# Layer 0 of a two-layer model on eight cores: where the second turn, the spread, the own queries and the denominators stand in four engines' orders

## The chip, the cores and the metric

One Trainium2 chip, all eight of its cores, each running the same program of 9,549 instructions on the whole of layer 0 and on its own 256 of the 2,048 rows in layer 1. The time is device microseconds of the slowest core. TensorE (PE) has two clock levels of its own, 1.2 and 2.4 GHz; the profile gives the granted clock as a share of 2.4 GHz.

## The reference, cut to what matters

Input: 2,048 rows of 256, fp32. Two layers, each an attention and a feed-forward on the same normed rows. Only layer 0 is touched.

```python
xn = layernorm(x)
# layer 0: linear attention with 16 heads of 16, and a gated feed-forward with 2:4 sparsity
q, k, v = heads(xn @ q_w.T + q_b), heads(xn @ k_w.T + k_b), heads(xn @ v_w.T + v_b)
qp, kp = elu(q) + 1, elu(k) + 1
kv = einsum('bhsd,bhse->bhde', kp, v)
z = einsum('bhsd,bhd->bhs', qp, kp.sum(axis=2))
attn = einsum('bhsd,bhde->bhse', qp, kv) / (z + 1e-6)
h = silu(xn @ w_gate) * (xn @ w_up)             # 1,024 wide
h_sparse = the two of every four of h with the largest magnitude
x = x + attn_out @ o_w.T + o_b + h_sparse @ w_down
xn = layernorm(x)                               # layer 1 reads this
x = x + causal_attention(xn) + mixture_of_experts(xn)
```

## The kernel before, in words

Every product of two fp32 matrices is made of three TensorE matmuls over a high and a low part of each operand (`PARTS`): ScalarE (ACT) makes the high part by a copy into the round type, VectorE (DVE) or GpSimd (POOL) the low part by subtracting it. Work is ordered by hand: each engine runs one list of calls in order, and semaphores tie them.

Layer 0 (`layer0`) takes the rows in four chunks of 512 (`NCH` = 4, `L` = 3 is the last). First all chunks are normed, turned (`turn`), and their queries and keys are made and summed (`key_token_sum`, `key_sum`). `key_sums` on GpSimd adds the key features of the chunks; `values` and `outer_weights` fold the value and output weights into one matrix `mo`; `denominators` makes z, whose RECIPROCAL on VectorE gives `zr`, and `spread(n)` hands it to the rows.

Then the feed-forward: `gate_up(n, i)` with i = 0 to 7 is a unit of twelve 128x512 matmuls. ScalarE's `silu` and VectorE's `member` (a product, L880) take it out of PSUM; `magnitude` (ScalarE), `compare` (L885), `count` (L896, L899), `keep` (L905), `kept_hi` (ScalarE, L623) and `kept_lo` (L913) do the sparsity of four units at a time, and `down(n, s)` (L401) multiplies half a chunk's kept values (48 matmuls into PSUM banks 0 and 1). `project(n)` (L414) adds the attention to the same banks, from what `divide` (L918) and `divided_lo` (L922) made. `second_sums` (L928) and `second_scale` take the chunk out and norm it for layer 1, `second_normed` (ACT L634, four tiles) applies the norm, `second_turn` (L476) turns the rows, `turned_hi`/`turned_lo` (L639, L940) split them, and `second_queries` (L489), `query_hi`/`query_lo` (L945) make this core's own queries. `key_fold(n, s)` (L501) multiplies them with the key weights, which `key_weights_hi`/`key_weights_lo` split.

All of gate, spread, turn, query and key share three pairs of PSUM banks in the order of the list `uses`: a use takes the pair of the one three places before it and waits (`bank_free`) until that one has been read out. So a gate unit waits for `member` three uses back. The SyncE queue (SP) issues `own_rows(n)`, four transfers of this core's rows of a chunk after `second_sums(n)`, and all raise one semaphore `own_in`; `second_normed(n)` overwrites the rows and so waits for all four. One round of TensorE's loop before is

```python
gate_up(n, 0); gate_up(n, 1); spread(n); gate_up(n, 2); project(n - 1)
gate_up(n, 3); down(n - 1, 1)
for i in range(4, NI0): gate_up(n, i)
second_turn(n - 1); down(n, 0); second_queries(n - 1)
```

## Time and profile before

| | us |
|---|---|
| median of the 3 runs shown (598.88 to 601.74) | 601.37 |
| profiled execution, its own time | 604.19 |
| its span, core 3, the slowest | 601.2 |
| spans of the other cores | 588.8 to 597.6 |
| TensorE busy on core 3 | 573.9 (95%) |
| VectorE busy | 346.4 (58%) |
| ScalarE busy | 293.4 (49%) |
| GpSimd busy | 122.6 (20%) |

Times in the profile count from the first instruction of a core. A row of the timeline gives start, duration, engine, line, operation and operands, how many instructions are merged in it and, in brackets, how long the engine stood idle before it and who ended that. The time between the starts of two blocks is what a block took in the stream; a row's duration has the last matmul's way through the array in it as well.

### The profile page before, as it was taken

The numbers are of one execution on the slowest core, as the hardware profiler recorded it, in microseconds if no ns is written. First come the engines' busy times: TensorE is split into PE (matmuls) and PEld (weight loads), VectorE is DVE, ScalarE is ACT, GpSimd is POOL, SyncE is SP. The second block draws the span as 40 slices with busy tenths as digits, with TensorE's granted clock in tenths as the row PEclk, the third lists the DMA queues.
The fourth block names the chain that finished last, engine by engine and source line by source line (L and its number), as shares of the span: only waits on it lengthen the run. The fifth ranks groups of instructions, "written<-read, shape, count | busy, mean of one in ns | idle before, by whom it ended". The sixth has DMA issues, their size and how long they took to land.

```text
span 601.2 us, 9549 instructions; the slowest of 8 cores (588.8 to 601.2 us)
## 1 busy us (share of the span) xinstructions
PE 573.9 (95%) x3686; PEld 517.8 (86%) x3686; DVE 346.4 (58%) x715; ACT 293.4 (49%) x553; POOL 122.6 (20%) x68
## 2 busy tenths in 40 slices
PE   3899999999999999788999999999999999999998
PEld 2788778798898897787899999999999999999997
DVE  5963149878768877956544445545544444523653
ACT  2665424327327328546444444443445444576662
POOL 0347800000000000013902000000000000089890
PEclk9988788788888999989999999999999999999999
DMA  7322000000001001110401100000001001257950
GB/s 235 89 87 72 5 1 0 1 2 4 1 1 40 2 0 40 36 39 4 128 1 36 35 1 2 1 2 1 1 0 38 1 1 54 72 156 198 276 170 17
DMA packets 13902, 27.78 MB, mean 46 GB/s; under 512 B 2449, under 2 KB 7074, under 8 KB 13858
## 3 DMA queue, kind: packets, MB, share of 16 engines
q1 hardware_dynamic: 13858, 27.18, 15.4%
q8 instruction: 29, 0.48, 0.3%
q14 instruction: 15, 0.12, 0.1%
HBM read 26.63 MB, written 0.28 MB: 45 GB/s over the span
## 4 chain that ended last, share of the span: by engine, by line
PE 45%; POOL 4%; DMA 2%; ACT 1%; issue 0%; DVE 0%; SPq 0%; DVEq 0%; POOLq 0%
PE ps L1353 16%; PE ps L1323 16%; PE ps L1341 5%; PE ps L1435 3%; PE ps L1445 2%; POOL w0l L1640 2%; POOL acc_r L1640 2%; DMA cst<-ctab 1%; PE ps L1361 1%; DMA estg<-in_wo 1%; ACT w0h L1538 1%; PE ps L1327 0%; PE ps L1399 0%; PE ps L1373 0%; ACT xTh L1542 0%
## 5 line engine op out<-in xcount | busy, mean ns | idle before, releaser
L1647 DVE TENSOR_REDUCE mx<-ps 128x1 f32<-128x1024 f32 (+7 forms) x48 | 42.5, 910 | 104.4 <-PE ps L1323 99.9
L1353 PE MATMUL ps<-room_r,w0h 128*128 128x256 f32 x272 | 78.2, 288 | 0.0
L1353 PE MATMUL ps<-room_r,w0l 128*128 128x256 f32 x272 | 76.9, 283 | 0.0
L1353 PE MATMUL ps<-acc_r,w0h 128*128 128x256 f32 x272 | 76.9, 283 | 0.0
L1640 POOL TENSOR_TENSOR w0l<-estg,w0h 128x1024 fp32r<-128x1024 f32 (+1 forms) x14 | 29.6, 2133 | 222.4 <-ACT w0h L1538 222.4
L1511 ACT ACTIVATE w0h<-ps 128x512 fp32r<-128x512 f32 x68 | 37.3, 596 | 60.9 <-PE ps L1341 60.7
L1504 ACT ACTIVATE qp_f<-ps,nb 128x1024 f32<-128x1024 f32 (+7 forms) x48 | 41.1, 864 | 42.2 <-DVE nb L1657 34.0
L381 PE MATMUL ps<-xTh,w0h 128*128 128x512 f32 x128 | 56.5, 442 | 1.4 <-DVE hh_f L880 1.1
L401 PE MATMUL ps<-w0h,room_r 128*128 128x256 f32 x256 | 52.1, 302 | 3.4 <-DVE room_r L913 3.4
L381 PE MATMUL ps<-xTl,w0h 128*128 128x512 f32 x128 | 54.9, 429 | 0.0
L381 PE MATMUL ps<-xTh,w0l 128*128 128x512 f32 x128 | 54.8, 428 | 0.0
L1323 PE MATMUL ps<-xTh,room_r 128*128 128x512 f32 (+2 forms) x160 | 50.9, 377 | 1.8 <-PEq L248 1.8
L1353 PEld LDWEIGHTS ps<-room_r,w0h 128*128 128x128 f32 x272 | 52.2, 192 | 0.0
L1353 PEld LDWEIGHTS ps<-acc_r,w0h 128*128 128x128 f32 x272 | 52.1, 191 | 0.0
L1353 PEld LDWEIGHTS ps<-room_r,w0l 128*128 128x128 f32 x272 | 52.0, 191 | 0.0
L1677 DVE TENSOR_TENSOR w0l<-ps,w0h 128x512 fp32r<-128x512 f32 x68 | 43.8, 684 | 13.8 <-ACT w0h L1511 13.8
L401 PEld LDWEIGHTS ps<-w0h,room_r 128*128 128x128 f32 x256 | 44.7, 213 | 4.2 <-issue 4.1
L796 POOL TENSOR_TENSOR hh_r<-hh_f,hh_r 128x1024 fp32r<-128x1024 f32 x2 | 4.8, 2395 | 183.0 <-ACT hh_r L653 183.0
L401 PE MATMUL ps<-w0l,room_r 128*128 128x256 f32 x128 | 38.5, 300 | 0.0
L1341 PE MATMUL ps<-ident,qp_f 128*128 128x128 f32 x272 | 35.9, 273 | 0.8 <-DVE w0l L1677 0.6
L1341 PEld LDWEIGHTS ps<-ident,qp_f 128*128 128x128 f32 x272 | 31.2, 140 | 5.1 <-issue 2.0
L381 PEld LDWEIGHTS ps<-xTh,w0h 128*128 128x128 f32 x128 | 27.6, 216 | 8.6 <-DVE hh_f L880 1.6
(282 smaller groups left out, 1508.4 us busy)
## 6 DMA issues: line engine op xcount, KB each, us to landing
qp_f<-in_wexp SPq DMA_DIRECT2D x16, 384.0 KB, 4.4
estg<-in_wexp SPq DMA_DIRECT2D x9, 384.0 KB, 5.0
room_f<-in_w SPq DMA_DIRECT2D x6, 512.0 KB, 3.5
estg<-in_wv SPq DMA_DIRECT2D x4, 512.0 KB, 7.7
estg<-in_wo SPq DMA_DIRECT2D x4, 512.0 KB, 4.7
acc_f<-in_x SPq DMA_DIRECT2D x3, 512.0 KB, 9.4
room_f<-in_w SPq DMA_DIRECT2D x4, 256.0 KB, 6.4
ksum_f<-in_wk SPq DMA_DIRECT2D x2, 512.0 KB, 4.7
```

Source lines behind the costliest of these rows:

```text
L381: e = nc.tensor.matmul(ps[:, pair("gate", n, i) + g, :], w[a][:, o:o + P], x[b][:, k, cols(n)], start=c == 0, stop=c == 5)
L401: e = nc.tensor.matmul(ps[:, t // 2, (t % 2) * D:(t % 2 + 1) * D], hs[a][:, j, t * P:(t + 1) * P], w[b][:, o:o + D], start=s == 0 and t % ...
L1323: e = nc.tensor.matmul(flat(a, a + w), place(qk[x], j, g)[:, k, :], xT[y][:, k, tok:tok + w], start=n == 0, stop=n == 5 and not ends, skip ...
L1341: e = nc.tensor.transpose(ps[:, turned(c), k * P:(k + 1) * P], pr[i % 2][:, t * P:(t + 1) * P], ident[:])
L1353: e = nc.tensor.matmul(ps[:, 6 + u % 2, 0:D], pt[a][:, t, :], xn[b][:, t - at, :], start=t == at and k == 0, stop=t == at + j and k == 2)
L1435: e = nc.tensor.matmul(ps[:, bank(u), z * OWN:(z + 1) * OWN], ring[a][u % RING][:, c + k * P:c + (k + 1) * P], xo[b][:, k, :], start=i == ...
L1445: e = nc.tensor.matmul(ps[:, Y + t, 0:D], hp[a][:, u % HSLOTS, t * P:(t + 1) * P], ring[b][u % RING][:, W2:W2 + D], start=False, stop=u == ...
L1504: nc.scalar.activation(pr[i % 2][:, a:b], flat(a, b), ACT.Exp, bias=nb[:, i % 2, k:k + 1], scale=SCALE, accum_out=rs[:, i, x:x + 1]).then_ ...
L1511: nc.scalar.activation(pth[:, c * TC:(c + 1) * TC, :], ps[:, turned(c), :].rearrange("p (t x) -> p t x", x=P), ACT.Copy).then_inc(pt_hi, 1)
L1640: nc.gpsimd.tensor_tensor(b, staged(k), a.bitcast(F32), ALU.subtract).then_inc(w_lo, 1)
L1647: nc.vector.tensor_reduce(mx[:, i % 2, x:x + 1], flat(a, b), AX.X, ALU.max).then_inc(mx_rdy, 1)
L1677: nc.vector.tensor_tensor(ptl[:, c * TC:(c + 1) * TC, :], ps[:, turned(c), :].rearrange("p (t x) -> p t x", x=P), pth[:, c * TC:(c + 1) * ...
```

## The change

It moves calls in the lists of all engines and leaves the arithmetic as it is.

- TensorE: `gate_up(0, 1)` stands ahead of `key_token_sum(3)`; `denominators` ahead of `values`; `spread(0)` and `gate_up(1, 0)` ahead of `down(0, 0)`. In the loop `second_turn(n - 1)` stands behind `down(n, 0)` and `second_queries(n - 2)` behind `gate_up(n, 0)` of the next round; the last queries of the loop stand behind the first two key folds. The list `uses` follows.
- VectorE takes the last key addition over from GpSimd and does RECIPROCAL and the low parts of `zr` and `mo` before `compare(0)`; `zr` lies in another place. `turned_lo` moves from the end of a round to between `compare` and `count` of the next, `query_lo` behind `member(n, 0)`, the last one behind `key_lo` of heads 0 to 3.
- ScalarE follows; `second_normed(n - 1)` and the first key weights come behind the round's last `magnitude`.
- GpSimd does the four `output_bias` behind all weight splits.
- The own rows of the last chunk have a semaphore for each tile (`own_last`), and each tile's norm waits for its own.

```diff
@@ -129,11 +129,13 @@
             uses.append(("gate", n, i))
+            if i == 0 and n >= 2:
+                uses.append(("query", n - 2, 0))
             if i == (1 if n else 7):
...
         if n:
-            uses += [("turn", n - 1, 0), ("query", n - 1, 0)]
-    uses += [("key", 0, 0), ("key", 0, 1), ("key", 1, 0), ("key", 1, 1), ("key", 2, 0), ("key", 2, 1), ("query", L, 0),
+            uses.append(("turn", n - 1, 0))
+    uses += [("key", 0, 0), ("key", 0, 1), ("query", L - 1, 0), ("key", 1, 0), ("key", 1, 1), ("key", 2, 0), ("key", 2, 1), ("query", L, 0),
              ("key", L, 0), ("key", L, 1)]
@@ -187,7 +189,7 @@
         moh, mol = [x[:, OFF_Q:OFF_Q + KT * D].rearrange("p (k o) -> p k o", k=KT) for x in (wh, wl)]
-        zr = bkv
+        zr = room[:, 8704:9216]
         zrh, zrl = [x[:, OFF_K:OFF_K + CH] for x in (wh, wl)]
@@ -201,6 +203,7 @@
         wk_in = [sem(f"a_wk_in{k}") for k in range(2)]
+        own_last = [sem(f"a_own_last{k}") for k in range(TC)]
         (id_in, b_in, c_in, st_rdy, var_rdy, sqrt_rdy, rstd_rdy, nb_rdy, w_hi, w_lo, xn_rdy, bo_add, xT_ps, xh_rdy, xl_rdy, q_ps, k_ps,
@@ -260,7 +263,8 @@
                     for j in range(n * TC, (n + 1) * TC):
-                        sp.dma_start(resid[(j % HG) * R:(j % HG + 1) * R, j // HG, :], acc[0:P:CORES, j, :]).then_inc(own_in, 16)
+                        sp.dma_start(resid[(j % HG) * R:(j % HG + 1) * R, j // HG, :], acc[0:P:CORES, j, :]).then_inc(
+                            own_in if n < L else own_last[j % TC], 16)
@@ -301,7 +305,9 @@
                 wk_load(3)
-                sp.wait_ge(own_in, 16 * NT)
+                sp.wait_ge(own_in, 16 * TC * L)
+                for k in range(TC):
+                    sp.wait_ge(own_last[k], 16)
@@ -417,7 +423,6 @@
                     pe.wait_ge(ksum_rdy, L)
-                    pe.wait_ge(kz_rdy, 1)
                     for k in range(KT):
@@ -518,22 +523,26 @@
                 gate_up(0, 0)
+                gate_up(0, 1)
                 key_token_sum(3)
-                gate_up(0, 1)
                 key_sum()
                 gate_up(0, 2)
+                denominators()
                 values()
                 gate_up(0, 3)
-                denominators()
                 outer_weights()
...
                 gate_up(0, 7)
+                spread(0)
+                gate_up(1, 0)
                 down(0, 0)
-                spread(0)
                 for n in range(1, NCH):
-                    gate_up(n, 0)
+                    if n >= 2:
+                        gate_up(n, 0)
+                    if n >= 2:
+                        second_queries(n - 2)
                     gate_up(n, 1)
@@ -542,12 +551,12 @@
                         gate_up(n, i)
+                    down(n, 0)
                     second_turn(n - 1)
-                    down(n, 0)
-                    second_queries(n - 1)
                 project(L)
...
                 key_fold(0, 1)
+                second_queries(L - 1)
                 down(L, 1)
@@ -629,8 +638,11 @@
                     act.wait_ge(nb_rdy, n + 1)
-                    act.wait_ge(own_in, 16 * TC * (n + 1))
+                    if n < L:
+                        act.wait_ge(own_in, 16 * TC * (n + 1))
                     for t in range(n * TC, (n + 1) * TC):
+                        if n == L:
+                            act.wait_ge(own_last[t % TC], 16)
                         nc.scalar.activation(acc[:, t, :], acc[:, t, :], ACT.Identity, bias=nb[:, t:t + 1], scale=rstd[:, t:t + 1]).then_inc(n2_rdy, 1)
@@ -694,37 +706,39 @@
                 silu(0, 0)
+                silu(0, 1)
                 act.wait_ge(kx_ps, NCH)
                 nc.scalar.activation(kxh, ps[:, 0, :].rearrange("p (k d) -> p k d", k=KT), ACT.Copy).then_inc(kx_hi, 1)
-                silu(0, 1)
                 magnitude(0, 0)
+                magnitude(0, 1)
                 silu(0, 2)
-                magnitude(0, 1)
+                act.wait_ge(z_ps, 2)
+                nc.scalar.activation(zr, ps[:, 1, :], ACT.Identity, bias=eps[:, 0:1]).then_inc(z_eps, 1)
+                magnitude(0, 2)
                 act.wait_ge(kvm_rdy, KT)
...
                 silu(0, 3)
-                magnitude(0, 2)
                 magnitude(0, 3)
-                act.wait_ge(z_ps, 2)
-                nc.scalar.activation(zr[:], ps[:, 1, :], ACT.Identity, bias=eps[:, 0:1]).then_inc(z_eps, 1)
                 act.wait_ge(mo_ps, 1)
                 nc.scalar.activation(moh.rearrange("p k o -> p (k o)"), ps[:, 0, :], ACT.Copy).then_inc(mo_hi, 1)
+                act.wait_ge(z_rdy, 1)
+                nc.scalar.activation(zrh, zr, ACT.Copy).then_inc(zr_hi, 1)
                 silu(0, 4)
                 silu(0, 5)
+                magnitude(0, 4)
                 kept_hi(0, 0)
-                magnitude(0, 4)
                 silu(0, 6)
...
                 magnitude(0, 6)
-                act.wait_ge(z_rdy, 1)
-                nc.scalar.activation(zrh, zr[:], ACT.Copy).then_inc(zr_hi, 1)
                 silu(0, 7)
...
                     if n >= 2:
+                        turned_hi(n - 2)
+                    silu(n, 0)
+                    if n >= 2:
                         query_hi(n - 2)
-                    silu(n, 0)
                     kept_hi(n - 1, 1)
@@ -738,19 +752,18 @@
                     silu(n, 5)
-                    second_normed(n - 1)
                     magnitude(n, 4)
...
                     magnitude(n, 5)
-                    if n == L:
-                        key_weights_hi(0)
                     silu(n, 7)
                     magnitude(n, 6)
-                    turned_hi(n - 1)
                     magnitude(n, 7)
+                    second_normed(n - 1)
+                key_weights_hi(0)
+                key_weights_hi(1)
+                turned_hi(L - 1)
+                kept_hi(L, 1)
                 query_hi(L - 1)
-                key_weights_hi(1)
-                kept_hi(L, 1)
                 act.wait_ge(causal_in, 16)
@@ -795,21 +808,18 @@
-                output_bias(0)
-                output_bias(1)
                 weights_lo(2)
...
                 weights_lo(5)
-                output_bias(2)
                 weights_lo(6)
...
                 weights_lo(7)
-                output_bias(3)
                 weights_lo(8)
-                key_sums(3)
                 weights_lo(9)
+                for n in range(NCH):
+                    output_bias(n)
                 pool.wait_ge(wq_hi, 1)
@@ -988,18 +998,23 @@
                 key_features(L)
+                dve.wait_ge(kf_rdy, NCH)
+                dve.wait_ge(ksum_rdy, L - 1)
+                nc.vector.tensor_tensor(ksum[:], ksum[:], kf[L % 2], ALU.add).then_inc(ksum_rdy, 1)
...
                 member(0, 0)
+                member(0, 1)
                 dve.wait_ge(kx_hi, 1)
...
                 nc.vector.memset(kz, 0.0).then_inc(kz_rdy, 1)
-                member(0, 1)
                 dve.wait_ge(c_in, 64)
...
                 member(0, 2)
+                dve.wait_ge(z_eps, 1)
+                nc.vector.reciprocal(zr, zr).then_inc(z_rdy, 1)
                 dve.wait_ge(kvT_ps, 1)
@@ -1007,32 +1022,32 @@
                 member(0, 3)
+                dve.wait_ge(zr_hi, 1)
+                nc.vector.tensor_tensor(zrl, zr, zrh.bitcast(F32), ALU.subtract).then_inc(zr_lo, 1)
+                dve.wait_ge(mo_hi, 1)
+                nc.vector.tensor_tensor(mol.rearrange("p k o -> p (k o)"), ps[:, 0, :], moh.rearrange("p k o -> p (k o)").bitcast(F32),
+                                        ALU.subtract).then_inc(mo_lo, 1)
                 compare(0)
...
                 member(0, 5)
-                dve.wait_ge(mo_hi, 1)
-                nc.vector.tensor_tensor(mol.rearrange("p k o -> p (k o)"), ps[:, 0, :], moh.rearrange("p k o -> p (k o)").bitcast(F32),
-                                        ALU.subtract).then_inc(mo_lo, 1)
                 kept_lo(0)
                 member(0, 6)
-                dve.wait_ge(z_eps, 1)
-                nc.vector.reciprocal(zr[:], zr[:]).then_inc(z_rdy, 1)
                 member(0, 7)
-                dve.wait_ge(zr_hi, 1)
-                nc.vector.tensor_tensor(zrl, zr[:], zrh.bitcast(F32), ALU.subtract).then_inc(zr_lo, 1)
+                divide(0)
                 compare(1)
                 count(1)
-                divide(0)
                 divided_lo(0)
...
                         compare(g)
+                        turned_lo(n - 2)
                         count(g)
+                    member(n, 0)
+                    if n >= 2:
                         query_lo(n - 2)
-                    member(n, 0)
                     keep(g)
@@ -1050,11 +1065,10 @@
                     member(n, 7)
-                    turned_lo(n - 1)
                 g = 2 * NCH - 1
...
                 count(g)
-                query_lo(L - 1)
+                turned_lo(L - 1)
                 keep(g)
@@ -1062,6 +1076,7 @@
                     key_lo(h)
+                query_lo(L - 1)
                 second_sums(L)
```

## Rows read from the trace of the kernel before

**Rows 1.** Cores: span, mean granted clock.
```profile
core 3: 601.2 us, clock 0.941
...
core 7: 596.1 us, clock 0.979
```

**Rows 2.** Windows of core 3: busy time by engine, PEclk, DMA.
```profile
35.00:195.00 160.00, 157.73 (x776) 135.06 (x775) 103.90 (x176) 74.17 (x116) 27.39 (x12) 0.80 0.06 17
...
240.00:260.00 20.00, 16.73 (x116) 16.07 (x116) 17.54 (x29) 11.25 (x20) 4.08 (x2) 0.91 0.09 27
```

**Rows 3.** The page's clock row: 40 equal slices, tenths.
```profile
PEclk9988788788888999989999999999999999999999
```

**Rows 4.** Timeline of TensorE on core 3, first stretch.
```profile
52.53 4.37 PE L346 MATMUL ps<-room_f 128*128 128x256 f32 x16
56.51 0.66 PE L381 MATMUL ps<-xTh,w0h 128*128 128x512 f32 x1
...
60.55 4.49 PE L346 MATMUL ps<-room_f 128*128 128x256 f32 x16 [0.50 <-DVE room_f L868]
...
68.66 2.38 PE L423 MATMUL ps<-ones,ksum_f 128*128 128x8 f32 x16 [0.46 <-POOL ksum_f L787]
...
75.38 0.44 PE L441 MATMUL ps<-room_r,w0h 128*128 128x256 f32 x2
...
91.85 0.43 PE L381 MATMUL ps<-xTh,w0h 128*128 128x512 f32 x1
...
95.00 0.43 PE L381 MATMUL ps<-xTh,w0h 128*128 128x512 f32 x1
...
105.09 0.55 PE L467 MATMUL ps<-w0h,hdb 32*128 32x512 f32 x1
...
106.36 0.55 PE L381 MATMUL ps<-xTh,w0h 128*128 128x512 f32 x1
...
119.81 0.30 PE L414 MATMUL ps<-w0h,ath 128*128 128x256 f32 x1
...
126.17 0.30 PE L401 MATMUL ps<-w0h,room_r 128*128 128x256 f32 x1
...
132.58 0.44 PE L381 MATMUL ps<-xTh,w0h 128*128 128x512 f32 x1
```

**Rows 5.** The same, last chunk and the end of layer 0.
```profile
222.80 0.40 PE L381 MATMUL ps<-xTh,w0h 128*128 128x512 f32 x1
...
231.42 0.50 PE L381 MATMUL ps<-xTh,w0h 128*128 128x512 f32 x1 [0.27 <-DVE room_f L880]
...
234.84 0.73 PE L476 MATMUL ps<-ident,acc_f 128*128 128x128 f32 x2 [0.39 <-ACT acc_f L634]
...
254.51 0.36 PE L401 MATMUL ps<-w0h,room_r 128*128 128x256 f32 x1 [3.27 <-DVE room_r L913]
...
267.69 0.73 PE L476 MATMUL ps<-ident,acc_f 128*128 128x128 f32 x2 [1.39 <-ACT acc_f L634]
...
282.94 0.47 PE L1323 MATMUL ps<-xTh,room_r 128*128 128x512 f32 x1 [1.83 <-PEq L248]
```

**Rows 6.** Timeline of VectorE on core 3.
```profile
83.98 3.50 DVE L885 TENSOR_TENSOR room_f<-room_f 128x1536 bf16<-128x1536 f32 x3 [0.76 <-ACT room_f L615]
...
89.57 1.43 DVE L896 TENSOR_TENSOR room_f<-room_f 128x512 bf16<-128x512 bf16 x4
...
92.25 2.50 DVE L905 SCALAR_TENSOR_TENSOR hh_f<-room_f,hh_f 128x512 f32<-128x512 bf16 x4
...
98.86 3.35 DVE L1021 RECIPROCAL bkv<-bkv 128x512 f32<-128x512 f32 x1
...
241.94 3.48 DVE L885 TENSOR_TENSOR room_f<-room_f 128x1536 bf16<-128x1536 f32 x3
```

**Rows 7.** Timeline of ScalarE on core 3, the last norm.
```profile
266.95 2.07 ACT L634 ACTIVATE acc_f<-acc_f,nb,rstd 128x256 f32<-128x256 f32 x4 [1.40 <-DMA resid<-acc_f]
```

**Rows 8.** Timeline of SP's queue on core 3, the last own rows.
```profile
263.27 2.35 SPq L263 DMA_DIRECT2D resid<-acc_f  x4
```

## The prediction, on record before the change was run

> **What bounds the kernel now.** First the cores: core 3 is the slowest at 601.2 us and sets the run, while core 7 ends at 596.1 [rows 1]. The page of core 3 has TensorE busy for 95% of the span, so only time in which TensorE stands still or runs at a lower clock can be won. Next the clock: in the windows, core 3 was granted 0.80 on average from 35 to 195 us (with short dips to half), and over 0.9 in the long attention part behind 283 us by the page's row of fortieths [rows 2, 3]; core 7's span is shorter mostly because it ran layer 0 at the full 2.4 GHz, apart from dips to 1.2 [rows 1]. The change touches layer 0 alone, which ends where the first score matmul of L1323 starts, at 282.94. So I walk TensorE's timeline of core 3 through layer 0 in three stretches, and take the attention behind it as a fixed 318 us that moves as a block.
>
> **Stretch 1, first gate unit to project(0): 56.51 to 119.81, 63.3 us.** The pure work: values, outer weights, denominators and four gate units ran without a stall from 75.38 to 95.00, 19.6 us. A gate unit is 3.15 (91.85 to 95.00); seven more are in the stretch, 22.1. The token sum before the first unit took 3.98 (52.53 to 56.51), the key sum 2.4, a spread 1.27 (105.09 to 106.36), twice, a down half 6.4 (126.17 to 132.58). Together 57.0, so 6.3 us of the stretch are stalls and half-clock stretches [rows 4]. The rows name the stalls: 0.50 before the last token sum (key features late on VectorE), 0.46 before the key sum (the addition on GpSimd), and the rest around down(0,0), the spreads and gate(1,2) at 119.81 minus its length, where VectorE was late.
>
> What the edits do here. gate_up(0,1) now stands before key_token_sum(3): 3.15 us of work covers the 0.50. The last key sum moves from GpSimd to VectorE, which is idle until the first member; I price it at nothing here and at no more than a comparison group (3.50) at worst, and it is ready a whole token sum (3.98) before it is needed. The output biases go behind all weight splits on GpSimd; their first reader is second_sums(0), over 50 us later. The denominator chain (denominators, z copy, RECIPROCAL of 3.35, its high and low part) is done before gate(0,4) instead of after the first down, so the 3.35 leaves VectorE's crowded part [rows 6].
>
> Then VectorE has to be walked, as it sets the PSUM pairs free. TensorE ends outer_weights at 56.5 + 9.45 (three units) + 3.98 + 2.4 + 10.2 (19.6 less the three later units) = 82.5. ScalarE's two copies and VectorE's two low parts (0.6 each, a quarter of the 2.50 of four such operations) let compare(0) begin at about 85, a microsecond later than the 83.98 of before. From there: compare 3.5, member 0.6, count 2.7 (89.57 to 92.25), keep 2.4, member(0,5) 0.6: 94.9; kept_lo 2.4 and member(0,6) 0.6: 98.0; then member(0,7) behind its SiLU near 99.7 [rows 6]. TensorE ends gate(0,7) at 82.5 + 12.6 = 95.1 and spread(0) needs member(0,5) (94.9): no stall, 96.4. gate(1,0) needs the pair that member(0,6) frees at 98.0: a stall of 1.6. Behind it gate(1,0), down(0,0), gate(1,1), spread(1), gate(1,2) are 3.15 + 6.4 + 3.15 + 1.27 + 3.15: 115.1. divide(0), compare(1), count(1) and divided_lo(0) put member(1,0) at about 109, before spread(1) ends at 112, so gate(1,2) no longer waits. Gain 119.81 - 115.1 = **4.7 us**. Bounds: 6.3 if nothing stalls, 3.0 if the 1.6 us stall brings a dip to half clock, which cost 1.5 around down(3,1) (stretch 3).
>
> **Stretch 2, project(0) to the end of down(2,1) at 222.80.** Here second_turn goes behind down(n,0), own queries behind the next gate unit, and second_normed behind the chunk's last magnitude. On core 3 at 0.81 a unit takes 3.15 instead of 2.73 (222.80 to 231.42 is three units and a wait of 0.4), which already hides every late normed tile; I saw no stall on it. So the gain is **0**. What is late next: TensorE asks for turned rows one unit (2.7 to 3.15) after the turn. Its two high parts (1.1) start half a turn in, and VectorE's low parts come behind compare, which by its place starts right behind the last magnitude, some 2.5 us before the turn. That closes with 0.6 to 1.3 us to spare. Queued behind turned_hi on ScalarE is silu(n,0) and behind turned_lo the count; both have two units of slack. Bounds -1 to +1.
>
> **Stretch 3, the last chunk and the tail: 222.80 to 282.94, 60.1 us.** The clock is full again, and the stalls show: 0.27 before gate(3,7) (unchanged: member(3,4) comes behind the sums as before), then second_turn(2) with 0.39 and slow steps, as it takes tiles at ScalarE's pace, 2.07 for four [rows 5, 7]. Behind the turn down(3,0), own queries, project, key_fold, and then 3.27 us of waiting for kept_lo(7), down(3,1) starting 31.7 after the stretch's start. In the new order: gate(3,4) to (3,7) 11.4, down 5.8, turn 0.9, project 2.9, two key folds 2.9, queries 2.75: TensorE is ready at 26.7. VectorE: compare(7) started at 241.94, 19.1 into the stretch, because member(3,6) and member(3,7) waited for SiLUs behind second_normed, the key-weight copy and its DMA, and turned_lo stood ahead. With these moved it starts at about 14.8; compare 3.5, count 2.7, turned_lo 1.2, keep 2.4, kept_lo 2.5 give 27.1. So down(3,1) starts at 27.1: **4.6 us**. key_weights_hi(0) moves from before silu(3,7) to behind the norms, its GpSimd half (2.4) still ends before key_fold(0,0) at 21.0. The stall of 3.27 also falls in a window (240 to 260) with granted clock 0.91; the 48 matmuls of down(3,1) are part of 254.51 to 267.69, 13.2 us, where 48 + 36 matmuls at the pace of stretch 3 take 10.3 and the wait behind them 1.4: **1.5 us** of half clock that goes with the stall [rows 2, 5]. Last, second_normed(3) waited 1.40 for the four own-row transfers together, which SP issued over 2.35 us [rows 7, 8]. With a semaphore each, tile 0 can start when its bias is there; the tiles come at 0.52 and the transfers at 0.59, so the last one no longer holds the first. Of the 1.40 about 0.4 is VectorE's own bias chain: **1.0 us** (0.6 to 1.4). Against it, query_lo(2) now stands before second_sums(3): **-0.25**, up to -1.3 if key_lo is late too. Sum 6.85, bounds 4 to 8.
>
> **Sum.** 4.7 + 0 + 6.85 = 11.5 us. The profiled execution took 604.19 with a span of 601.2 (3.0 around it), so it becomes 592.7. The runs shown have a median of 601.37, 2.8 below the profiled one; on their scale 601.37 - 11.5 = **589.9 us**. Cores at full clock gain more (the turn stall of some 1.6 us in each of two more chunks, more half-clock dips), but they do not set the end while core 3 is held at 0.81.
>
> A page beside this: the Trainium skill, "TensorE: Matmul & The Clock Gate", Part 1, says a peak-current limiter takes the whole die to 13/16 once three of its cores run dense matmuls, and holds it while the load lasts. The trace agrees only with the level (0.81 in core 3), not with "holds", since the clock is back above 0.9 in the denser attention part. By its rule a kernel with fewer stalls would stay at 13/16 for longer; what that would cost here is the second rival.
>
> **Rivals.** (a) No core is held at 0.81 in the measured executions. For it: core 7's 596.1 + 3.0 = 599.1 is close to the lowest run shown, 598.88. Then a core like 7 sets the end and gains core 3's 11.5, the 3.2 of the turns and up to twice that in half-clock dips: 576 to 583, say **580**. Chance 0.2. (b) The slower side: with fewer pauses core 3 stays at 0.81 beyond 195 us. A microsecond at 0.81 costs 1 - 2.73/3.15 = 0.13 us, so 11.5 us are eaten by 87 us more of it, which is the rest of layer 0; from 110 us more, into attention, the kernel is slower by over 0.5%; at 120 us more it takes 589.9 + 16 = **606**. Against it: attention has no pauses and kept its clock. Chance 0.06. (c) VectorE becomes the bound: it is needed for the turn's low parts within one unit, is 58% busy on average but full from compare(0) on, and if each chunk loses 2 us there and the first stall is followed by half clock, 3 x 2 + 1.7 of the gain are gone: **597.5**. Chance 0.12. (d) The gain is there but TensorE's half-clock dips move elsewhere: 596 to 601, no measurable change at its end. Chance 0.07. The forecast itself, 585 to 595: 0.55.
>
> **How the numbers follow.** About 0.5%, 3 us, is what a measurement of this kernel can tell from no change. Below 598.4: the forecast, (a), most of (c) and a little of (d): 0.87. Within: 0.07. Slower: (b), 0.06. The range takes in (a) from 578 and (c) to 597.5, rounded to 597, leaving out some 0.15.
>
> **What would show it.** On core 3: L346 without wait at its fourth sum; a wait of 1 to 2 us at gate(1,0) on VectorE's L880; gate(1,2) starting near 112; no wait of L476 on ScalarE in chunks 0 to 2; down(3,1) waiting under 1 us on L913; L1323 starting near 271.5. Wrong if the windows show 0.81 past 200 us or on more cores, if L489 waits for xTl in every chunk, or if down(3,1) still waits 3 us.

## The result, and the profile after

Four runs of the changed kernel took 579.98 to 581.09 us, median **580.19**; four of the kernel before beside them had a median of 601.56. The ratio is **0.963**, 95% interval 0.9572 to 0.9689: 3.7% faster, 21.4 us between the medians. Every ratio here compares executions in like states of the clock, so it is not the quotient of the medians, and a few executions in the sets below, with cores at mean clocks of 0.81 to 0.92, took 609 to 652 us. The forecast was 589.9 in a range of 578 to 597. The direction and the range held, and the value is that of rival (a), a run in which no core is held at the 0.81 clock.

The first thing to look at is again the cores. View: spans and mean granted clocks, changed kernel.

```profile
core 0: 576.4 us, clock 0.994
core 1: 577.4 us, clock 0.990
...
core 7: 574.5 us, clock 0.997
```

All eight lie between 0.990 and 0.997, against 0.941 on the core that set the end before [rows 1]. The page's clock row says the same. View: the page, tenths of full clock in 40 equal slices.

```profile
PEclk9999998999999999999999999999999999999999
```

The 7s and 8s that core 3 had from the third to the thirteenth slice [rows 3] are gone, but for the one slice that holds a stall, below. The eight spans also lie closer together, 574.5 to 577.4, where the cores of before that were not held spread from 588.8 to 596.1. So the absence of held cores and the order may both have a part in the 21.4 us, and a comparison of medians alone can't split them. TensorE's timeline on core 1 (the slowest core, and the one of this kernel that is read throughout) gives the order's part.

```profile
51.60 0.58 PE L387 MATMUL ps<-xTh,w0h 128*128 128x512 f32 x1
...
57.27 3.61 PE L352 MATMUL ps<-room_f 128*128 128x256 f32 x16
...
87.19 0.47 PE L472 MATMUL ps<-w0h,hdb 32*128 32x512 f32 x1 [1.60 <-DVE room_f L890]
...
90.10 0.80 PE L387 MATMUL ps<-xTh,w0h 128*128 128x512 f32 x1 [1.75 <-DVE room_f L890]
...
220.03 1.03 PE L481 MATMUL ps<-ident,acc_f 128*128 128x128 f32 x8
...
227.50 0.47 PE L494 MATMUL ps<-xTh,xoh 128*128 128x512 f32 x1 [0.68 <-DVE xTl L950]
...
232.31 0.36 PE L407 MATMUL ps<-w0h,room_r 128*128 128x256 f32 x1 [1.83 <-DVE room_r L923]
```

The reader is to see four things. The first gate unit (L387) starts at 51.60, not at 56.51 [rows 4], in a stretch where I had foreseen no gain. The last key token sum (L352) has no wait, where before it waited 0.50 on core 3 and 2.44 on core 6, which kept its clock. The head has two waits on VectorE, 1.60 at spread(0) and 1.75 at gate(1,0), and behind the second a matmul takes 0.80 and not 0.47 to 0.58: TensorE came back at half clock. And the first turn in the last chunk takes its eight tiles without a wait (220.03), while down(3,1) still waits 1.83, against 3.27 before [rows 5].

### The profile page after: what moved, and what is told of

The parts are those of the page before. It is cut to its first block, busy times and chain, and to the rows that moved or that the text cites. A ratio compares the mean times of both kernels' runs of the same rounds, so it can differ in the third digit from the quotient of the medians.

```text
span 577.2 us, 9550 instructions; the slowest of 8 cores (574.5 to 577.4 us)
## 1 busy us (share of the span) xinstructions
PE 551.8 (96%) x3686; PEld 498.5 (86%) x3686; DVE 347.1 (60%) x716; ACT 292.9 (51%) x553; POOL 122.3 (21%) x67
## 4 chain that ended last, share of the span: by engine, by line
PE 54%; DVE 0%; issue 0%; ACT 0%; DVEq 0%
PE ps L1368 17%; PE ps L1338 17%; PE ps L1450 6%; PE ps L1356 5%; PE ps L1460 3%; PE ps L1414 2%; PE ps L1428 2%; PE ps L1376 1%; PE ps L1342 0%; PE ps L1388 0%; PE ps L1438 0%; DVE w0l L1692 0%; ACT w0h L1526 0%; DVE qp_f L1851 0%; DVEq L1271 0%
## 5 line engine op out<-in xcount | busy, mean ns | idle before, releaser
L1519 ACT ACTIVATE qp_f<-ps,nb 128x1024 f32<-128x1024 f32 (+7 forms) x48 | 41.1, 864 | 43.4 <-DVE nb L1672 33.6
L387 PE MATMUL ps<-xTh,w0h 128*128 128x512 f32 x128 | 52.1, 407 | 2.6 <-DVE room_f L890 2.6
L1338 PE MATMUL ps<-xTh,room_r 128*128 128x512 f32 (+2 forms) x160 | 52.1, 385 | 1.8 <-PEq L251 1.8
L387 PE MATMUL ps<-xTh,w0l 128*128 128x512 f32 x128 | 50.6, 395 | 0.0
L387 PE MATMUL ps<-xTl,w0h 128*128 128x512 f32 x128 | 50.5, 395 | 0.0
L407 PE MATMUL ps<-w0h,room_r 128*128 128x256 f32 x256 | 47.4, 283 | 1.8 <-DVE room_r L923 1.8
L407 PEld LDWEIGHTS ps<-w0h,room_r 128*128 128x128 f32 x256 | 40.4, 192 | 2.5 <-issue 2.2
L407 PE MATMUL ps<-w0l,room_r 128*128 128x256 f32 x128 | 36.2, 283 | 0.0
L1338 PEld LDWEIGHTS ps<-xTh,room_r 128*128 128x128 f32 x160 | 30.3, 193 | 6.2 <-issue 2.0
```

The source lines that it names most:

```text
L387: e = nc.tensor.matmul(ps[:, pair("gate", n, i) + g, :], w[a][:, o:o + P], x[b][:, k, cols(n)], start=c == 0, stop=c == 5)
L407: e = nc.tensor.matmul(ps[:, t // 2, (t % 2) * D:(t % 2 + 1) * D], hs[a][:, j, t * P:(t + 1) * P], w[b][:, o:o + D], start=s == 0 and t % ...
L1338: e = nc.tensor.matmul(flat(a, a + w), place(qk[x], j, g)[:, k, :], xT[y][:, k, tok:tok + w], start=n == 0, stop=n == 5 and not ends, skip ...
L1519: nc.scalar.activation(pr[i % 2][:, a:b], flat(a, b), ACT.Exp, bias=nb[:, i % 2, k:k + 1], scale=SCALE, accum_out=rs[:, i, x:x + 1]).then_ ...
```

## The experiments

Three sets of runs, each on one chip with its own runs of the kernel before. "Held" is a core whose mean clock is 0.93 to 0.95 because layer 0 ran at 0.81 for part of the way; "free" one at 0.97 or more.

| run | median us | ratio, 95% | cores |
|---|---|---|---|
| set 1: before beside it | 605.4 | | mixed |
| e1 before again | 608.34 | 1.0077, 1.0008 to 1.0146 | mixed |
| e2 biases moved, only | 602.56 | 1.0037, 0.9996 to 1.0079 | nearly all held |
| e3 change, biases back | 585.17 | 0.9745, 0.9688 to 0.9803 | free |
| e4 rounds and tail only | 593.89 | 0.9875, 0.9808 to 0.9942 | free |
| set 2: before beside it | 604.76 | | mixed |
| e5 change again | 580.52 | 0.9669, 0.9583 to 0.9754 | free |
| e2b biases moved, only | 592.78 | 0.9867, 0.9799 to 0.9934 | free |
| e6 head edits only | 586.94 | 0.9774, 0.9706 to 0.9842 | free |
| e7 members and turn | **573.56** | 0.9551, 0.9484 to 0.9619 | free |
| set 3: before beside it | 602.66 | | mixed |
| e8 e7, turned_hi first | 593.46 | 0.9851, 0.9775 to 0.9926 | nearly all held |
| e9 change, turned_lo first | 595.49 | 0.9895, 0.9797 to 0.9993 | mostly held |
| e10 change, one semaphore | 598.31 | 0.9932, 0.9893 to 0.9970 | mostly held |
| e11 change, down first | 600.31 | 0.9977, 0.9943 to 1.0011 | mostly held |

**The theory** after the result: the order saves TensorE's pauses, and the rest came from the clock. **Rivals**: the biases on GpSimd, priced at nothing, carry a good part of it; or the new clock itself is a consequence of the change.

**e1, the kernel before again, nothing edited.**

> The kernel before, unchanged. Theory A: the granted clock of 0.81 on two cores is part of how this kernel runs; most executions show some cores with a mean clock of 0.93 to 0.95 and a span near 601, and those at full clock end near 589 to 596. Rival B: the 0.81 was chance of one execution; then most executions have all cores at 0.98 and above and still take 599 to 602, and the difference of the two kernels is nearly all removed stalls and half-clock dips.

The expectation of held cores (A) came in the main: 10 of the 12 executions had a held pair or more, and the two with all cores free took 600 and 601. In one execution both kinds of core stand side by side. View: cores of e1.

```profile
core 0: 604.8 us, clock 0.943
core 1: 605.7 us, clock 0.934
core 2: 591.9 us, clock 0.985
core 3: 598.1 us, clock 0.977
```

The clock falls in pairs of cores, and a held pair costs some 7 to 14 us against free neighbours on the same program. Executions of the kernel before in which all eight were free took 597 to 601 in sets 1 and 2 (one 603) and 600 to 603 in set 3, those with a held pair 604 to 612. So before is not one number.

**e2 and e2b, the output biases alone moved.** The same kernel on two chips.

```
+ for n in range(NCH):          # behind weights_lo(9)
+     output_bias(n)
- output_bias(0); output_bias(1)   # ahead of weights_lo(2)
- output_bias(2)                   # behind weights_lo(5)
- output_bias(3)                   # behind weights_lo(7)
```

> The kernel before with nothing but the four output biases on GpSimd moved behind the weight splits (key sums stay there). Theory A (GpSimd's 4.7 us of output_bias 0 and 1 from 20.6 us on hold up VectorE's one-input operations, which the norms of chunks 2 and 3 are): norm rows 1.4 instead of 2.1 and 2.4 us, the variance row 0.17 instead of 1.3, the first gate unit starts 3 to 4 us earlier, time 596 to 598 or less. Rival B (the earlier start of the changed kernel comes from the loads or from another edit): norms and first gate unit as before, time 600 to 602.

> The kernel before with the biases alone moved, once more. Theory C: nearly every core at a mean clock of 0.94 again, 601 to 604. Rival D: most executions at full clock, which by the cores that stayed free last time (586 to 589) would be 590 to 592.

On the second chip, all cores free, it took 592.78: 4 to 8 us below a free run of before (596.6 to 600.9 beside it). The mechanism is in VectorE's timeline. View: VectorE, kernel before, core 6 (a free core).

```profile
21.66 1.33 DVE L836 TENSOR_SCALAR rstd<-mv 128x4 f32<-128x4 f32 x1
...
24.10 0.16 DVE L840 RECIPROCAL rstd<-rstd 128x4 f32<-128x4 f32 x1
24.30 2.12 DVE L845 TENSOR_SCALAR room_f<-acc_f,mv,rstd 128x256 f32<-128x256 f32 x4
...
27.86 2.43 DVE L845 TENSOR_SCALAR room_f<-acc_f,mv,rstd 128x256 f32<-128x256 f32 x4
```

View: GpSimd, the same core and time.

```profile
20.57 4.72 POOL L792 TENSOR_TENSOR acc_f<-acc_f,bo 128x1024 f32<-128x1024 f32 x2 [20.13 <-DMA resid<-in_heads]
28.23 1.27 POOL L782 TENSOR_TENSOR w0l<-room_f,w0h 128x512 fp32r<-128x512 f32 x1 [2.93 <-ACT w0h L570]
```

View: VectorE, changed kernel, core 1, the rstd and the two groups of norms.

```profile
21.68 0.17 DVE L846 TENSOR_SCALAR rstd<-mv 128x4 f32<-128x4 f32 x1
...
23.16 1.38 DVE L855 TENSOR_SCALAR room_f<-acc_f,mv,rstd 128x256 f32<-128x256 f32 x4
...
26.00 1.38 DVE L855 TENSOR_SCALAR room_f<-acc_f,mv,rstd 128x256 f32<-128x256 f32 x4
```

A tile of four numbers per partition took 1.33 us and not 0.17. It ended at 22.99; GpSimd's first bias, half of the pair's 4.72, ended near 22.9. So that operation stood still until GpSimd's was over, while a RECIPROCAL of the same size took its usual 0.16 inside the second bias. The four norms behind took 2.12 beside the second bias, and the next four, late by now, 2.43 beside a weight split (28.23), not 1.38 each. The key features that the first token sum needs end 2.9 us earlier without it. View: TensorE, kernel before, core 6.

```profile
31.48 5.41 PE L346 MATMUL ps<-room_f 128*128 128x256 f32 x16 [2.39 <-DVE room_f L868]
...
55.60 0.58 PE L381 MATMUL ps<-xTh,w0h 128*128 128x512 f32 x1
```

View: TensorE, changed kernel, core 1.

```profile
28.56 3.72 PE L352 MATMUL ps<-room_f 128*128 128x256 f32 x16 [1.31 <-DVE room_f L878]
```

TensorE's pause ahead of that sum shrinks from 2.39 to 1.31, and the first gate unit moves from 55.60 to 51.60. The runs bear this out core by core: it starts at 53.9 to 57.0 on the free cores of before that were read, at 54.2 to 57.9 on four cores of e3, which has the biases back, and at 50.6 to 52.0 with them moved (e2b and the changed kernel).

The Trainium skill, "SBUF — State Buffer", "SBUF: two separate sides", calls the port pair that the two engines share an exclusive lock, held for the whole instruction, while the other "fully blocks". The 22.99 against 22.9 agrees.

The move is not free at its new place: the four biases run there from 63.86 to 73.31 on core 1 of the changed kernel, and a VectorE product of 128x256 beside them (L1023) took 1.27 us and not the 0.42 of before, for which TensorE waited 0.23.

On the first chip (e2) the same kernel took 602.56, and the difference is the clock: the four cores that stayed free in one of its executions ended at 586 to 589, as in e2b (584 to 590). View: windows of core 0, kernel e2; the columns are the stretch, busy times of PE, PEld, DVE, ACT and POOL, then the granted clock, DMA share and GB/s.

```profile
35.00:195.00 160.00, 158.19 (x793) 136.44 (x793) 105.73 (x179) 73.97 (x116) 31.05 (x14) 0.80 0.05 15
200.00:260.00 60.00, 55.84 (x359) 49.56 (x358) 47.73 (x88) 31.95 (x53) 4.82 (x2) 1.00 0.07 20
```

View: the same window of core 0, kernel e2b.

```profile
35.00:195.00 160.00, 151.27 (x838) 127.63 (x837) 114.84 (x196) 77.09 (x122) 31.43 (x14) 0.98 0.06 16
```

At 0.80 TensorE is busy for 158.2 us and gets through 793 matmul records, at 0.98 for 151.3 and 838. In that execution of e2 a held pair ended at 598 beside the free ones: the hold costs about 10 us, twice the gain of the edit. What I had expected to be a clean reading of one edit was covered by the clock of the chip; only the second chip gave it. There the expectation that this program would be held again (C) missed.

**e3, the change with the biases put back** (the diff of e2 reversed, on the changed kernel).

> The changed kernel with the output biases back in their old places on GpSimd. Theory A: VectorE's norms take 2.1 and 2.4 us again, the first gate unit starts at 55 instead of 51.6, time 583 to 585. Rival B: 580 as the changed kernel. If a half-clock dip near 32 us comes back as well, it is the later start of the token sums, 1 to 2 us of the difference.

585.17 with every core free, 4.9 over the change's 580.3 (the middle of 580.19 and 580.52, also all free, but on other chips). Read from the other side, the biases are worth about 5 us.

**e4 and e6, the change in two halves.** e4 keeps the head of before and takes the edits of the rounds and the tail; e6 the reverse, with the biases.

```
e4: second_turn(n-1) behind down(n,0), second_queries(n-2) behind gate(n,0),
    second_normed behind magnitude(n,7), key weights behind it, own_last[k]
e6: gate_up(0,1) ahead of key_token_sum(3); spread(0), gate_up(1,0) ahead of down(0,0); denominators() ahead of values();
    key sum on VectorE; RECIPROCAL ahead of compare(0); biases behind the splits
```

> The kernel before with the edits of the rounds and the tail alone (second turn behind the down, own queries a unit later, norms and key weights behind the magnitudes, own-row semaphores); the first chunk's stage and GpSimd's order as before. By the walk at full clock: two rounds give 1.8 us each, the last chunk and tail 5 to 7, so 9 to 11 us, time 590 to 593. Rival: VectorE becomes the bound in the rounds and they give nothing; time 595 or more.

> The kernel before with the edits up to the first down alone (biases, gate unit, key sum on VectorE, denominators, spread and a unit ahead of the down); rounds and tail as before. Theory: the two parts add up; at full clock this one gives what the rounds-only kernel (590.6 to 594.8) leaves of the whole: 586 to 590, of which the biases are 4. Rival: the head's gain is lost in the rounds, where VectorE or the late norms set the pace; 593 or more. If the clock of 0.81 comes back with the early start, the cores show 0.94 and the time 595 to 600.

Free throughout: the head with the biases gives 586.94, and the rounds and tail on top of it another 6.4 (to 580.52 on the same chip, e5). e4 alone, 590.6 to 594.8, gives much the same against 597 to 601. Of the head, the biases are some 5, the rest 592.78 - 586.94 = 5.8. The parts add up to some 17, and a free run goes from 597 to 601 down to 580.5, by 16 to 20. So nearly all of the 21.4 us between the first medians is the change, biases included: three of the four runs of before there (598.9 to 601.7) lie where runs with all cores free lie.

**e5, the change again, on the second chip.**

> The changed kernel, unchanged, on the same chip as the kernel with the biases alone. Theory C: the granted 0.81 is called up by what the program does, and this program does not call it; every execution has all cores at 0.99, 580 us. Rival D: it was the chip or the hour; then cores at 0.94 show here as often as in the others, with executions of 588 to 590.

580.52, all cores free: the result repeats, on a chip on which 4 of the 7 executions of before had a held pair. That looked like theory C (this program does not call the hold up); set 3, with held cores in its near twins e9 and e10, contradicts it.

**e7, the two stalls that the change left.** Two members in the head, and turned_lo in the tail, are put in the order in which TensorE asks for them.

```
 member(0, 4)
+member(0, 5)
 count(0)
+member(0, 6)
 keep(0)
-member(0, 5)
 kept_lo(0)
-member(0, 6)
...
 compare(2 * NCH - 1)
-count(g)
 turned_lo(L - 1)
+count(g)
```

(and on ScalarE kept_hi(0,0) behind silu(0,7)).

> The changed kernel with two orders mended: in the first chunk member(0,5) and member(0,6) come ahead of keep(0) (ScalarE's SiLUs ahead of kept_hi), and in the last chunk turned_lo(2) comes ahead of count(7). Theory: the two waits of 1.6 and 1.75 us at spread(0) and gate(1,0) shrink to under 1 us together and the half-clock dip behind them (3 us) goes; in the tail count(7) no longer stands behind GpSimd's key-weight operation (2.1 us): 573 to 576. Rival: VectorE's total work sets the pace, the waits move to down(0,0) and to gate(1,2): 579 to 580.

573.56, the fastest kernel of the study, 7.0 us (1.2%) under the change on the same chip (e5). View: windows around the head, changed kernel, core 1.

```profile
80.00:120.00 40.00, 36.65 (x204) 31.40 (x203) 32.36 (x55) 14.48 (x24) 0.00 (x0) 0.91 0.00 1
```

View: the same of e7, core 6.

```profile
80.00:120.00 40.00, 39.38 (x227) 33.68 (x226) 37.41 (x64) 16.50 (x28) 0.00 (x0) 1.00 0.00 1
```

The clock over these 40 us goes from 0.91 to 1.00: two pauses of 1.60 and 1.75 cost TensorE 3.35 us of time, and the half clock behind the second another 2.55 (gate(1,0) took 5.28 from its start to the next block, a full-clock unit 2.73). The stretch from the first gate unit to the end of down(0,1) takes 67.7 us in the changed kernel and 62.6 in e7. The tail's part is 1.2, from 55.25 to 54.06, and its mechanism is again the two engines. View: GpSimd, changed kernel, core 1.

```profile
220.73 2.80 POOL L809 TENSOR_TENSOR hh_r<-hh_f,hh_r 128x1024 fp32r<-128x1024 f32 x1 [146.00 <-ACT hh_r L665]
```

View: VectorE, the same core and time.

```profile
221.29 3.52 DVE L906 TENSOR_TENSOR room_f<-room_f 128x512 bf16<-128x512 bf16 x4
224.73 1.42 DVE L909 TENSOR_TENSOR room_f<-room_f 128x512 bf16<-128x512 bf16 x4
226.07 1.28 DVE L950 TENSOR_TENSOR xTl<-ps,xTh 128x512 fp32r<-128x512 f32 x2
```

View: GpSimd, e7, core 6.

```profile
216.12 2.79 POOL L809 TENSOR_TENSOR hh_r<-hh_f,hh_r 128x1024 fp32r<-128x1024 f32 x1 [140.93 <-ACT hh_r L665]
```

View: VectorE, the same core and time.

```profile
217.51 1.29 DVE L950 TENSOR_TENSOR xTl<-ps,xTh 128x512 fp32r<-128x512 f32 x2 [0.85 <-ACT xTh L651]
218.71 1.50 DVE L906 TENSOR_TENSOR room_f<-room_f 128x512 bf16<-128x512 bf16 x4
```

The first half of count(7) takes 3.52 us beside GpSimd's key weights (which end at 223.53) and 1.42 to 1.50 without them. turned_lo, which reads one of its inputs from PSUM, takes 1.28 and 1.29 in both, though in e7 it lies inside GpSimd's operation. So e7 puts into the overlap an operation that does not mind it.

**e8, e7 with turned_hi(2) ahead of key_weights_hi(1) on ScalarE.**

```
 key_weights_hi(0)
-key_weights_hi(1)
 turned_hi(L - 1)
+key_weights_hi(1)
```

> The kernel with both orders mended, and on ScalarE turned_hi(2) ahead of the second key weights. Theory: in the last chunk turned_lo(2) waited 0.85 us for turned_hi; that wait goes and down(3,1), which waited 1.56 for kept_lo(7), starts 0.8 earlier: 572.6 to 573.0. Rival: the second key weights come a microsecond later and VectorE's wkl[1] waits instead; 573.5.

A miss. The last stretch (end of down(2,1) to the first scores) takes 54.03 where e7 took 54.06, and down(3,1) waits 1.55 as it did. VectorE gets to turned_lo earlier, and the count then falls back into GpSimd's operation and takes 2.3 again. The median, 593.46, lies above e7's only by the clock: nearly every core is held at 0.946, and a free pair in one execution ended at 568 and 570.

**e9, the changed kernel with only turned_lo(2) ahead of count(7)** (the second half of e7's diff).

> The changed kernel with turned_lo(2) ahead of count(7) alone. Theory (a bf16 count operation of VectorE stands still while GpSimd's key-weight subtraction runs): the first count group takes 1.5 instead of 3.5 us, own queries no longer wait 0.7, kept_lo(7) 1.2 earlier: 579.0 to 579.6. Rival: that loss was cover, time 580.3.

View: cores of e9.

```profile
core 0: 589.6 us, clock 0.947
core 1: 591.1 us, clock 0.945
core 2: 574.9 us, clock 0.994
core 3: 576.1 us, clock 0.997
core 4: 593.2 us, clock 0.946
core 5: 592.2 us, clock 0.947
core 6: 575.0 us, clock 0.997
core 7: 574.3 us, clock 0.994
```

One program, one execution: four cores end at 574 to 576, four at 590 to 593. On free core 2 the last stretch takes 54.05, 1.2 less than the changed kernel's 55.25, as it should; the time of the run says nothing of it. The medians of set 3 measure the clock of this chip, and below times are compared on free cores or, on held ones, behind the hold.

The held cores show one thing more, the case that the forecast was made for. View: TensorE, e9, core 0 (held), the two places of the head.

```profile
93.27 0.52 PE L472 MATMUL ps<-w0h,hdb 32*128 32x512 f32 x1 [0.28 <-DVE room_f L890]
...
96.19 0.80 PE L387 MATMUL ps<-xTh,w0h 128*128 128x512 f32 x1 [1.61 <-DVE room_f L890]
```

Here spread(0) waits 0.28 and gate(1,0) 1.61, where the changed kernel at full clock waits 1.60 and 1.75. e10's core 0 has the same 0.28 and 1.61.

**e10, one semaphore for all the last own rows**, as before the change.

```
-own_in if n < L else own_last[j % TC], 16)
+own_in, 16)
```

> The changed kernel with one semaphore for all own-row transfers, as before. Theory (the prediction's term of 1.0 us): second_normed(3) waits 1.4 for the last landing again; 581.3. Rival: turned_lo and the own queries set the pace behind it, and the wait is hidden: 580.3.

View: TensorE, e10, core 0.

```profile
260.36 0.73 PE L478 MATMUL ps<-ident,acc_f 128*128 128x128 f32 x2 [1.41 <-ACT acc_f L640]
```

The wait of 1.41 at the last turn is that of before, 1.39 [rows 5]; with the semaphores apart it is 0.43. The hold is long over by then, and the last stretch takes 56.59 against 55.25: the semaphores are worth 1.3 us.

**e11, the changed kernel with down(0,0) ahead of spread(0) and gate(1,0)**, as before the change.

```
-spread(0)
-gate_up(1, 0)
 down(0, 0)
+spread(0)
...
-    if n >= 2:
-        gate_up(n, 0)
+    gate_up(n, 0)
```

> The changed kernel with spread(0) and gate_up(1, 0) behind down(0, 0) again. Theory (what the order does is only to choose where TensorE waits for VectorE): one wait of 3.5 to 4 us before down(0,0) in place of 1.6 and 1.75, half clock behind it as well; 579 to 582. Rival (the unit ahead is a gain as the change means it): 583 or more.

View: TensorE, e11, core 3 (free).

```profile
88.62 0.55 PE L407 MATMUL ps<-w0h,room_r 128*128 128x256 f32 x1 [4.09 <-DVE room_r L921]
...
106.35 0.79 PE L387 MATMUL ps<-xTh,w0h 128*128 128x512 f32 x1 [2.46 <-DVE hh_f L888]
```

down(0,0) needs the low parts, the last thing VectorE makes, and waits 4.09 with nothing ahead of it; gate(1,2) waits 2.46 more. The wait is the theory's, but the time is the rival's: the free cores of e11 end at 581 to 585 (mean 582.9), where those of the changed kernel end at 573 to 579 (mean 576.3). From the first gate unit to the end of down(0,1) core 3 takes 72.6 us, and the changed kernel 67.7. So this move is worth about 5 us in its own stretch and some 6.5 by the spans; what makes the 1.5 between them is not shown.

## Why the prediction was right, and where it was not

**The cores.** I took a core held at 0.81 to set the end, as in the profile before, and gave the free run a chance of 0.2. It was the free run that came. The price of rival (a), 580 from 599.1, held to 0.2 us, and that is luck, as errors cancel: it left out the biases (about 5 us), while its terms for head and tail, 4.7 and 6.85, measured 3.0 and 3.05 between free cores, 5.5 less together. Its allowance for half-clock dips that go was needed: the four stretches come to 13.4 us between core 6 before and core 1 after (4.0 ahead of the first gate unit, 3.0, 3.3, 3.05), and a run goes from 597 to 601 down to 580.3, since the worst free core of before lost more to dips than core 6 did (588.8 at a mean clock of 0.991 against 596.1 at 0.979 for core 7). The attention was not quite the block that I took it for: behind layer 0 core 6 took 317.4 us before and core 1 319.3 after, as its first block of scores ran at half clock in part (4.28 us and not 2.84).

For the case of the forecast itself, held cores, set 3 gives the nearest reading. The held cores of before ended at 604.2 on average, those of the near twins e9 and e10 at 591.4 and 593.6: 11 to 13 us, where 11.5 were foreseen, though the biases, which the sum left out, are in it, and terms of the sum came out smaller. The level failed: runs of e9 and e10 took 595 to 600, not 589.9. The step is "on their scale 601.37 - 11.5": it takes the gain of a held core off a median that lies where free runs of before lie (597 to 603), while held ones took 604 to 612. The changed kernel itself was run only on chips where it stayed free.

**Stretch 1 (4.7 foreseen, bounds 3.0 to 6.3).** The steps before the first stall were right: no wait at the fourth token sum, and the price of nothing for the key sum on VectorE. Then it named one stall of 1.6 at gate(1,0); there were two, 1.60 at spread(0) and 1.75 at gate(1,0). For a held core that walk was nearly right: with 0 and 1.6 foreseen, core 0 of e9 and of e10 waits 0.28 and 1.61. At full clock the failed step is "spread(0) needs member(0,5) (94.9): no stall": my walk had TensorE at the pace of 0.81, a unit in 3.15. At 2.73 it was there at 85.4, 9.7 us ahead of the walk's 95.1; VectorE, whose operations take the same time at either clock (a comparison group 3.49 on core 0 of e9 as here), only 7.9 ahead, with member(0,5) done at 87.04 and not 94.9. (4.9 us of both leads are the earlier start of the first gate unit.) Its own bound, a dip to half clock behind the stall, came true. From the first gate unit to the end of down(0,1) the changed kernel takes 67.7 us on a free core, where before took 70.7 on one: 3.0, the low bound. With the stalls gone but for 0.62 (e7) it is 62.6. On held cores the same stretch took 74.8 and 76.1 before and 73.7 and 75.0 in e9 and e10: 1 us, below the bound.

**The biases (nothing foreseen; about 5 measured).** This is the largest missing term. The prediction asked who reads the biases, and found room of 50 us. It did not ask whom the operation disturbs while it runs: VectorE's norms stood beside it, on the way to TensorE's first long stretch. The row that gave it away was in the trace before (1.33 us for a 128x4 tile), in the part that I had called unchanged.

**Stretch 2 (0 foreseen, bounds -1 to +1).** True on a core at 0.81, where the longer units hide the turn: 90.2 us from the end of down(0,1) to the end of down(2,1) on core 3 before, 90.3 on core 0 of e9 and of e10. On free cores a round fell from 43.4 to 41.7 to 41.8, and the two give 3.3. The prediction said that full-clock cores would gain more there (3.2), and put it in rival (a); it is the right size.

**Stretch 3 (6.85 foreseen, bounds 4 to 8).** 60.1 us before on core 3, 58.3 on free core 6, 55.25 after: 4.9, or 3.05 on like cores. Of its terms, down(3,1) was to start 27.1 behind the end of down(2,1) and wait under 1 us; it starts at 29.5 and waits 1.83. The failed step is the 2.7 for count(7): it took 4.94, as GpSimd's key weights stood beside it, moved there by the same change. In front of it the own queries waited 0.68 for their low parts. The semaphores were sized 1.0 and are worth 1.3.

**Rivals.** (b), the limiter staying on longer, did not come: the held stretches of e9 and e10 end near 193 us, that of before near 195. (c), VectorE as bound, is right for two spots (spread(0) with gate(1,0), and down(3,1)), and wrong for the rounds. (d), dips that move elsewhere, came in small: the 1.4 us in the first block of scores on core 1.

The prediction cited the Trainium skill, "TensorE: Matmul & The Clock Gate", Part 1, for a limiter that takes a whole die and holds while the load lasts. The runs agree with the level only: e9's cores fall by pairs within a die, and e2's core 0 is back at 1.00 from 200 us on with TensorE 93% busy (55.84 of 60).

## What to carry to other kernels

Price a moved operation by what runs beside it as well as by who reads it: look in the trace for small operations of the neighbour engine that take many times their usual length, as 1.33 us for a 128x4 tile. When a stall goes, walk the queue of the engine that feeds the bound for its next two consumers, and put its operations in the order in which they are asked for; here that was worth another 7 us. Read the clock of every core before any median, and compare cores at the same clock: an edit worth 5 us was hidden whole behind a hold that costs 10 to 20. A walk of one engine against another holds for the clock at which it was made: redo it at the other clock before calling a place free of waits.

## What the runs showed of the hardware

**A hold at 0.81 comes in pairs of cores and has an end of its own.** Of cores (0,1), (2,3), (4,5), (6,7) a pair falls together. It lasted some 160 us in each case, wherever it began: from about 35 to 195 in e2 and in the kernel before [rows 2], from about 33 to 193 in e9, and later in e1. View: windows of core 0, kernel e1.

```profile
35.00:65.00 30.00, 27.56 (x149) 24.08 (x148) 10.75 (x15) 19.07 (x24) 19.45 (x9) 0.98 0.20 62
65.00:225.00 160.00, 157.34 (x780) 134.85 (x779) 112.00 (x192) 66.03 (x111) 8.25 (x5) 0.79 0.02 5
225.00:260.00 35.00, 31.07 (x196) 27.21 (x196) 31.42 (x60) 20.38 (x35) 2.41 (x1) 1.00 0.11 32
```

It cost more in the kernels with fewer pauses: 10 us in the kernel before and in e2 (598 against 586 to 589), 16 in e9 (591 against 575), near 20 in e8 (589 against 569). Behind it the granted clock was 1.00 again, short dips apart.

**What calls it up stays open.** The same kernel with the biases moved had nearly every core held on one chip (e2) and none on another (e2b). The kernel before had a pair held in 34 of its 57 executions on the three chips. On two of the chips the kernels with the biases moved (e2, e8 to e11) nearly always had most cores held, while e3 and e4, with the biases in their old place, had none (in one execution of e3 four cores ran at 0.88 to 0.92). That would fit a hold called up by an early dense start; but on the third chip none of the 16 executions with the biases moved (e2b, e5 to e7) had a held core. So neither the program nor the chip settles it alone.

**GpSimd holds VectorE up by kind of operation.** Beside a GpSimd addition or subtraction, VectorE's TENSOR_SCALAR went from 0.17 to 1.33 and, four of them, from 1.38 to 2.12 and 2.43; products and counts with two inputs in SBUF from 0.42 to 1.27 and from 1.42 to 3.52; one with an input from PSUM stayed at 1.28, and RECIPROCAL stayed at 0.16 (128x4) and at 3.35 (128x512, beside the moved biases, as before the change). Issue order counts too: on core 2 of e3 the pair of biases ran from 22.07 to 26.87, behind rstd, which took 0.17, and across the four norms, which took 5.72.
